# Drains replaced by semaphore waits, and a third PSUM buffer, in the edge passes of a graph network

**Profile.** The page is one execution under the profiler, slowest core; times in us unless marked ns, Lnnn a source line. Parts: engine busy times, 40 slices in busy tenths (PEclk is TensorE's granted clock), DMA queues, the critical chain, the costliest instruction groups (busy, mean ns, idle before and its releaser), DMA issues.

```text
span 36360.1 us, 88221 instructions
## 1 busy us (share of the span) xinstructions
PE 5739.5 (16%) x17232; PEld 3816.6 (10%) x17232; DVE 8477.8 (23%) x19279; ACT 822.9 (2%) x1366; POOL 24623.9 (68%) x23666
## 2 busy tenths in 40 slices
PE   0000024444434444441000000000020000200000
PEld 0000012333223322231000000000010000100000
DVE  1111123333323333332333332111111111100000
ACT  0000000000000000000000000000000000000000
POOL 7777765555555555556666667777757777577777
PEclk9999986666666666665555555555555555555555
DMA  1111100000000000001111111111111111100000
GB/s 48 16 15 15 15 14 14 14 14 14 14 12 14 14 14 14 13 14 20 29 30 30 30 25 23 27 26 27 26 31 24 23 24 23 22 12 12 12 12 12
DMA packets 900621, 713.68 MB, mean 20 GB/s; under 512 B 430939, under 2 KB 811237, under 8 KB 891629
## 3 DMA queue, kind: packets, MB, share of 16 engines
q0 software_dynamic: 757184, 268.63, 8.2%
q1 hardware_dynamic: 141136, 438.06, 3.3%
q10 hardware_dynamic: 1757, 1.35, 0.0%
HBM read 342.09 MB, written 364.36 MB: 19 GB/s over the span
## 4 chain that ended last, share of the span: by engine, by line
issue 33%; another core or an unknown queue 29%; POOL 19%; DVE 10%; PE 7%; DVEq 1%; ACT 0%; DMA 0%; POOLq 0%; ACTq 0%
POOL gb L370 19%; PE psB L540 4%; DVE prod L782 4%; DVE Sb L753 2%; DVE prod L785 2%; PE psB L598 1%; PE psA L531 1%; PE psA L587 0%; DVE prod L787 0%; POOL ext L385 0%; DVEq L786 0%; DVE prod L836 0%; DVE arena L810 0%; DVEq L808 0%
## 5 line engine op out<-in xcount | busy, mean ns | idle before, releaser
L540 PE MATMUL psB<-w2as,hid 128*128 128x256 f32 x12896 | 4093.2, 481 | 6071.7 <-issue 3913.6
L370 POOL DMA_INDIRECT gb<-tab1b,srci x3224 | 3166.0, 982 | 2417.3 <-DVE prod L787 1362.7
L370 POOL DMA_INDIRECT gb<-tab1a,srci x3224 | 3164.5, 982 | 2353.3 <-DVE prod L787 1356.3
L370 POOL DMA_INDIRECT gb<-tab3a,typi x3224 | 3501.1, 1086 | 1238.6 <-issue 983.6
L370 POOL DMA_INDIRECT gb<-tab2a,srci x3224 | 3322.4, 1031 | 1499.2 <-issue 973.8
L370 POOL DMA_INDIRECT gb<-tab3b,typi x3224 | 3473.3, 1077 | 1231.7 <-issue 1010.2
L370 POOL DMA_INDIRECT gb<-in_x,srci x3224 | 3476.7, 1078 | 1048.7 <-issue 1016.4
L370 POOL DMA_INDIRECT gb<-tab2b,srci x3224 | 3443.4, 1068 | 1042.5 <-issue 1042.5
L540 PEld LDWEIGHTS psB<-w2as,hid 128*128 128x128 f32 x12896 | 3028.4, 243 | 7451.7 <-issue 6317.1
L782 DVE TENSOR_TENSOR prod<-psB,gb 128x1024 f32<-128x1024 f32 x1612 | 1974.5, 1225 | 6845.0 <-remote 5529.1
L558 PE MATMUL psA<-cst,Sb 128*16 128x128 f32 (+2 forms) x5 | 1.9, 384 | 13840.4 <-remote 9331.1
(11 more groups left out here) (245 smaller groups left out, 4463.7 us busy)
## 6 DMA issues: line engine op xcount, KB each, us to landing
S2a<-Sb SPq DMA_DIRECT2D x62, 1404.0 KB
S2b<-Sb SPq DMA_DIRECT2D x62, 884.0 KB
gb<-in_x,srci POOLq DMA_INDIRECT x3224
gb<-tab1a,srci POOLq DMA_INDIRECT x3224
gb<-tab1b,srci POOLq DMA_INDIRECT x3224
gb<-tab2a,srci POOLq DMA_INDIRECT x3224
gb<-tab2b,srci POOLq DMA_INDIRECT x3224
gb<-tab3a,typi POOLq DMA_INDIRECT x3224
```

The lines of the kernel that those rows point to most:

```text
L370: pool.indirect_dma_start(gb[:, o:o + width], None, table, at(idx[:, t:t + 1])).then_inc(l_gat[k][c % 2], 16)
L540: m = pe.matmul(psB[g % 2][:, i * 256:(i + 1) * 256], hid[:, o:o + P], w2as[:, 256 * (g % 2):256 * (g % 2) + 256], start=True, stop=True)
```

**Old kernel.**

| | before |
|---|---|
| median of 3 runs | 36400.46 us |
| range | 36360.49 to 36404.75 us |
| profiled execution, its time | 36361.39 us |
| its span | 36360.1 us |
| GpSimd busy | 24623.9 us (68%) |
| VectorE busy | 8477.8 us (23%) |
| TensorE matmuls busy | 5739.5 us (16%) |
| ScalarE busy | 822.9 us (2%) |
| gathers of an edge-net pass, busy | 3166.0 us, 3224 instructions of 982 ns |

**Computes.**

```python
# layer 0: messages = x[src] * edge_probs[:, None] * weight; segment_sum over dst
# layer 1, the edge net
w = relu(edgefeats @ fnet_w1 + fnet_b1) @ fnet_w2 + fnet_b2
W = w.reshape(-1, nc, nc)
for _ in range(NREPEATS):                      # 2
    xj = hx[edge_src]
    m = einsum('ei,eio->eo', xj, W)
    agg = segment_sum(m, edge_dst, num_segments=n_nodes) * inv_deg[:, None]
    hx = gru_cell(agg, hx, ...)
# layer 2: two attention layers, a softmax over the edges of each destination
# layer 3: two relational layers, a weight matrix per edge type
```

**Change tried.** In the passes over the edges every drain of VectorE becomes a wait on a semaphore that an earlier VectorE instruction counts up. A new semaphore, `d_reduce`, counts the edge net's reductions; the matrices go through three PSUM buffers instead of two, and TensorE waits for `d_reduce` in place of `d_product`. `d_gbfree` comes from a `nop` behind the last reduction. In the softmax passes some instructions change places, and the helper `edge_weight` is written into the pass; the core of the diff:

```diff
             def weights(g):
                 pe.wait_ge(a_hid, NH * rep + h + 1)
                 if g >= 2:
-                    pe.wait_ge(d_product, NG * rep + g - 1)
+                    pe.wait_ge(d_reduce, NG * rep + g - 1)
                 for i in range(4):
                     o = (h % 2) * 512 + i * P
-                    m = pe.matmul(psB[g % 2][:, i * 256:(i + 1) * 256], hid[:, o:o + P],
+                    m = pe.matmul(psB[g % 3][:, i * 256:(i + 1) * 256], hid[:, o:o + P],
...
             def sums(k, c, cols, data, decay):
                 stored(k, c)
-                v.drain()
+                v.wait_ge(d_gbfree, NCH * k + c + 1)
...
             def net_pass(rep):
                     arrived(k, c)
-                    v.drain()
+                    v.wait_ge(d_sum, NCH * k + c)
                     for i in range(TC // 4):
                         g = c * TC // 4 + i
                         v.wait_ge(t_weight, NG * rep + g + 1)
-                        v.drain()
-                        m = v.tensor_tensor(pr[i % 2], psB[g % 2][:, :].rearrange("p (t o i) -> p t o i", t=4, o=16),
-                                            bc(gv[:, 4 * i:4 * i + 4, :], 2, 16), ALU.mult).then_inc(d_product, 1)
+                        v.tensor_tensor(pr[g % 2], psB[g % 3][:, :].rearrange("p (t o i) -> p t o i", t=4, o=16),
+                                        bc(gv[:, 4 * i:4 * i + 4, :], 2, 16), ALU.mult).then_inc(d_product, 1)
                         if i:
-                            v.tensor_reduce(msg[:, 4 * i - 4:4 * i, :], pr[(i - 1) % 2], AX.X, ALU.add)
-                    v.drain()
-                    v.tensor_reduce(msg[:, TC - 4:TC, :], pr[(TC // 4 - 1) % 2], AX.X, ALU.add).then_inc(d_gbfree, 1)
+                            v.wait_ge(d_product, NG * rep + g)
+                            v.tensor_reduce(msg[:, 4 * i - 4:4 * i, :], pr[(g - 1) % 2], AX.X, ALU.add).then_inc(d_reduce, 1)
+                    v.wait_ge(d_product, NG * rep + g + 1)
+                    v.tensor_reduce(msg[:, TC - 4:TC, :], pr[g % 2], AX.X, ALU.add).then_inc(d_reduce, 1)
+                    v.wait_ge(d_reduce, NG * rep + g + 1)
+                    v.nop().then_inc(d_gbfree, 1)
                     sums(k, c, range(16), lambda q: msg[:, :, q], lambda q: same[:, span(c)])
...
             def typed_pass(k, width):
                     arrived(k, c)
-                    v.drain()
+                    v.wait_ge(d_sum, NCH * k + c)
                     v.tensor_tensor(pr, got(c, width), bc(wE[:, span(c)], 2, width), ALU.mult).then_inc(d_gbfree, 1)
-                    v.drain()
                     sums(k, c, range(width), lambda q: pr[:, :, q], lambda q: same[:, span(c)])
```

More of the change, by code:

```diff
@@ L162, in gnn_program @@
             sem(f"d_{n}") for n in ("first", "zero", "find", "count", "cum", "ends"))
-        d_gbfree, d_sum, d_product, d_xe, d_zz = (
-            sem(f"d_{n}") for n in ("gbfree", "sum", "product", "xe", "zz"))
+        d_gbfree, d_sum, d_product, d_reduce, d_xe, d_zz, d_soft = (
+            sem(f"d_{n}") for n in ("gbfree", "sum", "product", "reduce", "xe", "zz", "soft"))
         d_fix, d_fixexp, d_fixrow, d_input, d_evac, d_mid, d_act, d_block, d_stage, d_nodes = (
@@ L646, in vector_program @@
         def vector_program(v):
-            made = acts = gates_done = mids = fixes = exps = used = 0
+            made = acts = gates_done = mids = fixes = exps = used = soft = 0
             def setup():
@@ L762, in weighted_pass @@
                     arrived(0, c)
-                    v.drain()
+                    if c:
+                        v.wait_ge(d_sum, c)
                     v.tensor_tensor(pr[:, :, 16:24], bc(typi[:, span(c)], 2, 8), bc(io8, 1, TC), ALU.is_equal)
@@ L780, in net_pass, with softmax_pass @@
                         v.wait_ge(t_weight, NG * rep + g + 1)
-                        v.drain()
-                        m = v.tensor_tensor(pr[i % 2], psB[g % 2][:, :].rearrange("p (t o i) -> p t o i", t=4, o=16),
-                                            bc(gv[:, 4 * i:4 * i + 4, :], 2, 16), ALU.mult).then_inc(d_product, 1)
+                        v.tensor_tensor(pr[g % 2], psB[g % 3][:, :].rearrange("p (t o i) -> p t o i", t=4, o=16),
+                                        bc(gv[:, 4 * i:4 * i + 4, :], 2, 16), ALU.mult).then_inc(d_product, 1)
                         if i:
-                            v.tensor_reduce(msg[:, 4 * i - 4:4 * i, :], pr[(i - 1) % 2], AX.X, ALU.add)
-                    v.drain()
-                    v.tensor_reduce(msg[:, TC - 4:TC, :], pr[(TC // 4 - 1) % 2], AX.X, ALU.add).then_inc(d_gbfree, 1)
+                            v.wait_ge(d_product, NG * rep + g)
[4 more added lines that the diff above has]
+                    v.nop().then_inc(d_gbfree, 1)
                     sums(k, c, range(16), lambda q: msg[:, :, q], lambda q: same[:, span(c)])
-            def softmax_pass(k):
+            def softmax_pass(k, soft):
                 H, D, width, ef, used = (3, 16, 20, 12, (0, 1, 2) + tuple(range(4, 12))) if k == 3 else (1, 32, 36, 1, (0,))
@@ L813, in softmax_pass @@
                     v.tensor_scalar(nb, same[:, span(c)], -1.0, BIG, ALU.add, ALU.mult)
-                    v.drain()
-                    v.tensor_tensor(z3, gv[:, :, D:D + H], xs[:, :, 0:H], ALU.add)
                     if k == 3:
[L817 to L820, removed]
+                        tc, oh = typi[:, span(c)], v3(prod[:, 0:TC * 8], 8)
+                        v.tensor_tensor(oh, bc(tc, 2, 8), bc(io8, 1, TC), ALU.is_equal).then_inc(d_soft, 1)
+                        typed = soft = soft + 1
+                    v.wait_ge(d_xe, NCH * (k - 3) + c + 1)
+                    v.tensor_tensor(z3, gv[:, :, D:D + H], xs[:, :, 0:H], ALU.add).then_inc(d_soft, 1)
+                    logits = soft = soft + 1
+                    if k == 3:
+                        v.wait_ge(d_soft, typed)
+                        v.tensor_tensor(oh, oh, xs[:, :, 4:12], ALU.mult).then_inc(d_soft, 1)
+                        picked = soft = soft + 1
+                        v.scalar_tensor_tensor(tc, srci[:, span(c)], 8.0, tc, ALU.mult, ALU.add)
+                    v.wait_ge(d_soft, logits)
+                    v.scalar_tensor_tensor(e, zz, 0.2, zz, ALU.mult, ALU.max).then_inc(d_soft, 1)
+                    leaky = soft = soft + 1
+                    if k == 3:
+                        v.wait_ge(d_soft, picked)
+                        v.tensor_reduce(wE[:, span(c)], oh, AX.X, ALU.add)
+                    v.wait_ge(d_soft, leaky)
                     for h in range(H):
-                        v.tensor_tensor_scan(now[:, :, h], nb, e3[:, :, h], old[:, TC - 1, h:h + 1] if c else -BIG, ALU.add, ALU.max)
-                    v.drain()
-                    v.tensor_tensor(z3[:, 1:TC, :], now[:, 0:TC - 1, 0:H], now[:, 1:TC, 0:H], ALU.subtract)
+                        m = v.tensor_tensor_scan(now[:, :, h], nb, e3[:, :, h], old[:, TC - 1, h:h + 1] if c else -BIG, ALU.add, ALU.max)
+                    m.then_inc(d_soft, 1)
+                    maxima = soft = soft + 1
+                    v.wait_ge(d_soft, maxima)
                     if c:
@@ L828, in softmax_pass @@
                         v.memset(z3[:, 0, :], 0.0)
-                    v.tensor_tensor(p3, e3, now[:, :, 0:H], ALU.subtract)
-                    v.drain()
+                    v.tensor_tensor(z3[:, 1:TC, :], now[:, 0:TC - 1, 0:H], now[:, 1:TC, 0:H], ALU.subtract)
+                    v.tensor_tensor(p3, e3, now[:, :, 0:H], ALU.subtract).then_inc(d_soft, 1)
+                    shifted = soft = soft + 1
+                    v.wait_ge(d_soft, shifted)
                     v.tensor_scalar(e, zz, 0.0, None, ALU.min).then_inc(d_zz, 1)
@@ L838, in softmax_pass @@
                     sums(k, c, range(H, f), lambda q: pr[:, :, q - H], lambda q: v3(d0, H)[:, :, (q - H) // w])
[L840 to L848, removed]
+                return soft
             def typed_pass(k, width):
@@ L1165, in vector_program @@
                 elif k in (3, 4):
-                    softmax_pass(k)
+                    soft = softmax_pass(k, soft)
                 else:
```

**Predicted.** The edge-net loop of matmuls, products and reductions was taken to set the chunk's length, with gathers setting the pace elsewhere. 36.4 ms plus 2.1 ms for the new wait gave 38,500 us, range 34,000 to 40,000.

**Effect.** Change in run time: +6.2%.

| | before | after |
|---|---|---|
| median | 36401.06 us | 38671.47 us |
| range | 36360.49 to 36422.68 us | 38624.77 to 38676.56 us |
| ratio to before | | 1.0621, 95% interval 1.061 to 1.0633 |
| span of the profiled execution | 36360.1 us | 38647.4 us |

The change makes the kernel 6.2% slower. Nearly all of it lies in the two passes of the edge net. Their first product starts at 5051.7 us before and at 5050.4 us after; their last at 16305.8 and at 18575.5 us; what follows takes 20054 and 20072 us.

What follows compares the result with a forecast made beforehand.

Steps and rivals of the forecast that it cites:

- Only the edge net moves: All seven passes: time can move only in the edge net's two; in the other five gathers set the pace, VectorE has slack.
- The drains are not what stalls: Edge-net passes: ScalarE stalls without drains, so removing drains leaves the stalls; opposite case about 34.0 ms, faster given 0.30.
- TensorE's results are late while gathers run: Edge-net passes: VectorE and ScalarE both wait for late TensorE results; a product began after 13.82 us of idleness.
- The sum: Whole kernel: 36.4 ms before plus 2.1 ms from the new wait in the edge net gives 38.5 ms.
- a turn of the ring: Edge-net loop: one group's weights, product and reduction in series, 1.97 + 1.23 + 1.21 us and two hand-overs, 4.7 us.
- 1.9 us more per undisturbed step: Edge-net loop: added to about nine of a chunk's thirteen groups, 17 us per chunk, 2.1 ms over 124 chunks.
- the forecast turn: Edge-net loop: the 4.7 us forecast for one group in series, where undisturbed groups followed each other in 2.81 us.
- The second term: Stalled part of an edge-net chunk: the forecast's sum held no term for it, only the loss in undisturbed groups.
- The third buffer: Edge-net matrices: no gain forecast; three buffers or not, one group's weights, product and reduction run in series.

**Why the prediction was right.**

It forecast 38,500 us and slower; 38671.47 us was measured. **The main cause is the wait of TensorE on the reduction of two groups earlier.** VectorE issues that reduction behind the next group's product, so a group's matrices, its product and the reduction issued behind that product run in a ring: the next group's matrices start only when that reduction is done. The proof is twofold: with this wait alone moved, and drains and two buffers as before (one drain more in each chunk), the kernel took 38723.11 us; with the change whole but for this wait, which was put back on a product and let all three buffers be used, it took 35848.74 us, against 36390.4 us for the kernel before.

*Only the edge net moves.* The prediction gave the other five passes nothing. Up to the edge net's first product the two traces took 5051.7 and 5050.4 us, behind its last 20054 and 20072 us, and in between 11254 and 13525 us.

*The drains are not what stalls.* The prediction said so because ScalarE, which has no drains, stalled in the same places. This held: with the drains gone and the old wait and buffers kept, the kernel took 36371.56 us, 0.9994 of before. Over the whole kernel the drains cost no more than the waits that replaced them.

*TensorE's results are late while gathers run.* This was inferred; the trace of the kernel before shows it in its semaphore records. Their clock runs ahead of the timeline's by 10.71 us, as the counts of ScalarE's own ends give it (9013.52 for an end at 9002.81, 9067.61 for one at 9056.89); with that taken off:

```
TensorE's matmuls          begin      counted up   what waited starts
group's matrices           9000.73    9037.14      product 9037.24
hidden units               9002.63    9043.45      ScalarE 9043.48
the next group's matrices  9016.91    9055.35      product 9055.44
```

Each waiter starts within 0.1 us of the count; the counts come 36 to 41 us after the matmuls began, while the timeline puts the end of the hidden units' matmuls at 9003.75. By the Trainium skill's "Perfetto Trace Analysis" (Tensor Engine Instruction), the reported end of a matmul is worked out and not observed, and its semaphore is counted only when PSUM has acknowledged the data. The trace agrees that a count can come long after the reported end, here 40 us (9003.75 and 9043.45); where the matmuls spent that time it does not show. One row was read wrongly: the forecast took the matrices begun at 9000.73 for those of the product at 9015.53. Counted by groups of eight matmuls, that product's were begun at 8997.02 and ended by the timeline at 8999.01, which leads to the same conclusion.

That the gathers are the ground is shown by leaving 51 of 52 of them out: 30103.9 us in a single execution, and no step from one product to the next over 7 us left inside a chunk. In the kernel before, 372 of the 374 steps of over 8 us inside chunks overlap a gather, and so do 540 of 1076 steps of up to 7 us: a long stall comes with a gather, but a gather does not always bring one. Whether GpSimd's instructions or the transfers that they start hold TensorE up, and by what path, is open.

*The sum was right in total and wrong in two of its terms.* It took a turn of the ring at 4.7 us, with 1.97 us for a group's matmuls, and so 1.9 us more per undisturbed step. Over all short steps, those of up to 7 us from one product to the next, the mean rose from 2.79 to 5.31 us, by 2.5 us. A turn without a stall, between the products at 8997.39 and 9003.68 us, measured 6.29 us, because the matmuls took 3.75 us. The rows of granted clock, the kernel before in an undisturbed stretch first, then the kernel after in one (stretch, its length, busy us of TensorE's matmuls, its weight loads, VectorE, ScalarE and GpSimd, the granted clock, DMA share, GB/s):

```profile
9057.00:9071.00 14.00, 13.13 (x44) 9.10 (x44) 13.14 (x18) 1.38 (x2) 1.25 (x2) 0.87 0.00 0
```

```profile
8992.00:9024.00 32.00, 22.59 (x44) 13.61 (x44) 12.50 (x12) 1.37 (x2) 0.00 (x0) 0.53 0.01 3
```

Before, TensorE was busy for 13.13 of 14 us and most of the stretch ran at the 2.4 GHz level (0.87 granted); after, it stood idle in every turn and stayed near the 1.2 GHz level (0.53). The Trainium skill's "TensorE: Matmul & The Clock Gate" (Part 1) has this clock follow how busy the array has been of late; the trace agrees, with 0.87 and 0.53. These two stretches lie far apart; over the two passes as a whole the granted clock was 0.68 before and 0.63 after, and a group's matmuls took 2.59 and 3.18 us on the mean. Where the clock was high, the ring of the kernel after came out close to the forecast turn (granted 1.00 from 12607.7 to 12609.8 us):

```profile
12605.30 1.23 DVE L782 TENSOR_TENSOR prod<-psB,gb 128x1024 f32<-128x1024 f32 x1 [3.93 <-PE psB L540]
...
12607.79 1.97 PE L540 MATMUL psB<-w2as,hid 128*128 128x256 f32 x8 [1.09 <-DVE prod L786]
...
12609.80 1.22 DVE L782 TENSOR_TENSOR prod<-psB,gb 128x1024 f32<-128x1024 f32 x1 [2.15 <-PE psB L540]
```

This turn took 4.50 us. So the path was right, and the term that was too small is the matmuls' duration: 1.97 us was read from one row at the high clock, and the loop mostly ran below it.

The second term was missing: the stalled part of a chunk gave time back. The number of long steps, over 7 us, fell from 533 to 467 and their sum by 790 us, and the mean of a long step hardly changed (15.47 and 15.96 us). One reading, not tested, is that fewer groups meet the gathers when each undisturbed step takes longer. The counts fit it: 942 steps inside chunks overlapped a gather before and 835 after, and 43% and 41% of them were long. Short steps cost 3061 us more, in part because there are 66 more of them, 24.7 us in each of 124 chunks where 17 were forecast; 6.4 us came back; 18.3 us is left. The two errors nearly cancel: that 38,500 lies so close to 38671.47 is in part luck.

*The third buffer.* The prediction gave it nothing, and under the ring that is right. Let loose from it, with TensorE waiting for the product of three groups earlier, it is worth 1.4% (35848.74 against 36390.4 us), so the change had something to win, and lost it in one wait.

**What to carry to other kernels.**

When a wait is moved from one instruction of an engine to a later one, write down what stands between the two in that engine's order: a wait on a reduction that is issued behind the next product also waits for the next product, and no number of buffers brings the overlap back. Before removing an instruction that seems to stall, look for another engine that stalls at the same time without it. A matmul's duration read in a full stretch should not be carried into a loop that lets TensorE run empty; here eight matmuls took 1.97 us in the row that was used, and 3.18 us on the mean in the loop.

**What the runs showed of the hardware that was not expected.**

- While GpSimd's gathers ran, TensorE's counts came 36 to 41 us after the matmuls began in the stretch read, and products and activations alike waited for them. With 51 of 52 gathers left out the two passes took 5.0 ms in place of 11.3 ms.
- Drains that were replaced by waits on the engine's own semaphores, in all seven passes over the edges, changed the time by a factor of 0.9994 (0.9985 to 1.0004).
- A third PSUM buffer was worth 1.4% although the matmuls are busy for only 16% of the span, once TensorE's wait let it be used (35848.74 against 36390.4 us). That more groups then stand ready when a stall ends is a reading, not a measurement.
